# First stage of an attention and mixture-of-experts kernel: one batch per turn, against a pipeline over three batches

## The diff under test

Stage one becomes a pipeline over batches. A turn now holds the four chunks of batch b, the projections, rotation and routing of batch b + 1, the moments and normalisation of batch b + 2, and the norming of the output of batch b - 1, interleaved chunk by chunk. There is a turn before the first one, with no chunks, and a tail behind the last, with the norming alone; the last turn but one has no normalisation, and the last no projections. The rotation pairs neighbouring partitions (the columns of Wq and Wk are reordered on the host), and the swap is made by two transfers from `qs` to `qswap` on SP's queue instead of the shuffle. The normalisation is two passes on ACT in place of DVE's. The 32 PE transposes and their 8 copies are replaced by a store of the normalised rows to DRAM (`normed_rows`) and four transposing transfers back. `x16`, `xT` and `qkT` have two buffers; to make room `qs` and `og` lie in `stage`, and the scaled Wo is parked in DRAM and loaded at the start of stage three. The four roots of a batch are taken at once. Expert loads and zero rows of SP stand behind the stores of the last batch.

```diff
-SWAP = [(i + HD // 2) % HD for i in range(HD)]
+PAIRED = [i // 2 + (HD // 2) * (i % 2) for i in range(HD)]
...
 def pass_a_order():
 
-    order = [("qk", u) for u in range(2, 6)] + [("rank", 0)] + [("qk", u) for u in range(6, 2 * NG)]
-    order += [("v", 0), ("gate", 0), ("gate", 1), ("v", 1), ("gate", 2), ("gate", 3), ("v", 2)]
+    order = []
     for c in range(TPB):
         if c < TPB - 1:
             order += [("kt", c)]
         order += [("sc", c, h) for h in range(HQ)]
         if c == 0:
-            order += [("v", TPB - 1)]
-        if c == TPB - 1:
-            order += [("xh", 0), ("xl", 0), ("xh", 1), ("xl", 1)]
-        if c == TPB - 1:
-            order += [("xh", 2), ("xl", 2), ("xh", 3), ("xl", 3)]
+            order += [("rt", 0)]
+        order += [("qk", 2 * c), ("rb", c)]
+        if c == 1:
+            order += [("rank", 0)]
         if c:
             order += [("ms", c - 1)]
         order += [("o", c)]
-        if c:
-            order += [("rb", c - 1)]
         if c < TPB - 1:
             order += [("kv", c)]
-    return order + [("small", 0), ("ms", TPB - 1), ("qk", 0), ("rb", TPB - 1), ("rt", 0),
-                    ("qk", 1)]
+        order += [("qk", 2 * c + 1)]
+        if c == TPB - 1:
+            order += [("ms", c)] + [("gate", g) for g in range(NG)]
+        order += [("v", c)]
+    return order + [("small", 0)]
 
...
 def ahead(stage):
 
-    return int(stage[0] in ("xh", "xl", "small", "rt") or stage[0] == "qk" and stage[1] < 2)
+    return {"small": 2, "rt": 1, "qk": 1, "rank": 1, "v": 1, "gate": 1, "rb": -1}.get(stage[0], 0)
...
+            def store_x(r, j):
+                wait(sp, "xhi_ready", r, j + 1)
+                wait(sp, "xlo_ready", r, j + 1)
+                apart(sp)
+                sp.dma_start(row_d[bass.ds(r[0] * SEQ + (r[1] * SEQ + j * P), P), :],
+                             x16[:, r[1] % 2, j, :]).then_inc(S(f"row_out{j}"), 16)
...
+            def turn_x(r, j):
+                if j == 0:
+                    filled(sp, r, "v", TPB - 1, row=-2)
+                    apart(sp)
+                    wait(sp, "xT_out", r, -16 * TPB)
+                    apart(sp)
+                wait(sp, f"row_out{j}", r, 16)
+                apart(sp)
+                sp.dma_start_transpose(
+                    xT[:, r[1] % 2, :, :, j * P:(j + 1) * P].rearrange("p a c n -> p (a c) n"),
+                    row_d[bass.ds(r[0] * SEQ + (r[1] * SEQ + j * P), P), :]).then_inc(S("xT_ready"), 16)
+
...
+            def swap(r, u):
+                wait(sp, "qs_ready", r, u + 1)
+                apart(sp)
+                wait(sp, "qk_ready", r, u - 1)
+                apart(sp)
+                for a_ in range(2):
+                    sp.dma_start(qswap[a_:P:2, u % 2, :], qs[1 - a_:P:2, u % 2, :]).then_inc(S(f"swap_in{u % 2}"), 16)
...
+            def turn_of_a(base, par, own=True, nxt=True, third=True):
+                prev, row, following, after = ((base, par + d) for d in (-1, 0, 1, 2))
+                if third:
                     for j in range(TPB):
+                        load_x(after, j)
+                if own:
+                    load_raw(row)
                 for c in range(TPB):
+                    if c == 2 and third:
+                        store_x(after, 2)
+                        store_x(after, 3)
                         for j in range(TPB):
+                            turn_x(after, j)
+                    if nxt:
+                        swap(following, 2 * c)
+                    if c == 1 and third:
+                        store_x(after, 0)
+                        store_x(after, 1)
+                    if c == 3 and third:
+                        for j in range(TPB):
+                            store_columns(after, j)
+                    if nxt:
+                        swap(following, 2 * c + 1)
+                    if own:
+                        store_o(prev, c)
+
+            turn_of_a(0, -1, own=False)
+            with sp.Fori(0, NB // 2 - 1) as g:
+                turn_of_a(g * 2, 0)
+                turn_of_a(g * 2, 1)
+            turn_of_a(NB - 2, 0, third=False)
+            turn_of_a(NB - 2, 1, nxt=False, third=False)
+            for c in range(TPB):
+                store_o((NB - 1, 0), c)
+            wait(sp, "raw_max", (NB - 1, 0), 3)
+            load_expert(0)
+            load_expert(1)
+
+            sp.wait_ge(counts_ready, 1)
+            for e in range(E):
+                n = sp.value_load(count_i[0:1, e:e + 1], min_val=0, max_val=NTOK)
+                sp.dma_start(xg[bass.ds(n + e * REG, P), :], zeros[:, :]).then_inc(zero_rows, 16)
...
-            def high(r, j):
+            def normalize(r, j):
+                wait(act, "shift_ready", r, j + 1)
                 if j == 0:
+                    wait(act, "scattered", r, -16 * TPB * TOPK)
+                act.activation(x16[:, r[1] % 2, j, 0:DM], x_t[:, j, :], ACT.Identity, scale=rstd[:, j:j + 1],
+                               bias=shift_x[:, j:j + 1]).then_inc(S("xhi_ready"), 1)
+                act.activation(x_t[:, j, :], x_t[:, j, :], ACT.Identity, scale=rstd[:, j:j + 1],
...
+            def turn_of_a(base, par, own=True, nxt=True, third=True):
+                prev, row, following, after = ((base, par + d) for d in (-1, 0, 1, 2))
+                for c in range(TPB):
+                    if own:
+                        widen(prev, c)
+                    if c == 1 and third:
+                        normalize(after, 0)
+                        normalize(after, 1)
+                    if nxt:
+                        silu_qk(following, 2 * c)
+                    if c == 0 and nxt:
+                        exponents(following)
+                    if c == 1 and nxt:
+                        rank_read(following)
+                    if c and own:
+                        sums_read(row, c - 1)
+                    if c == 1 and third:
+                        normalize(after, 2)
+                        normalize(after, 3)
+                    if own:
+                        high_o(prev, c)
+                        squares(row, c)
+                    if nxt:
+                        silu_qk(following, 2 * c + 1)
+                    if c == 1 and nxt:
+                        gate_high(following)
+                    if c == TPB - 1:
+                        if own:
+                            sums_read(row, c)
+                            roots(row)
+                        if nxt:
+                            for g in range(NG):
+                                gates(following, g)
+                        if third:
+                            gate_read(after)
+                    if nxt:
+                        values(following, c)
+
...
+            def rotate(r, u):
+                p = r[1] % 2
+                wait(dve, f"swap_in{u % 2}", r, 32 * (u // 2 + 1))
+                apart(dve)
+                dve.tensor_tensor(qswap[:, u % 2, :], qswap[:, u % 2, :], T("sin"), ALU.mult).then_inc(S("sin_done"), 1)
+                wait(dve, "sin_done", r, u + 1)
+                wait(dve, "cos_done", r, u + 1)
+                if u == 0:
+                    filled(dve, r, "o", TPB - 1, row=-2)
+                dve.tensor_tensor(qkT[:, p, u, :], qcos[:, u % 2, :], qswap[:, u % 2, :],
+                                  ALU.add).then_inc(S("qk_ready"), 1)
...
+            def turn_of_a(base, par, own=True, nxt=True, third=True):
+                prev, row, following, after = ((base, par + d) for d in (-1, 0, 1, 2))
                 for c in range(TPB):
+                    if c == 0:
+                        if own:
+                            rotate(row, 2 * NG - 1)
+                    elif nxt:
+                        rotate(following, 2 * c - 1)
+                    if own:
+                        if c < TPB - 1:
+                            decayed_keys(row, c)
+                        for h in range(HQ):
+                            masked(row, c, h)
+                    if c == 0 and nxt:
+                        logits(following)
+                    if c == 1 and third:
+                        moments(after, 2)
+                        moments(after, 3)
+                    if c == 2 and nxt:
+                        g_low(following)
+                        place(following)
+                    if c == 3 and own:
+                        magnitudes(row)
+                    if own:
+                        normed(prev, c)
+                        gated(row, c)
+                        if c < TPB - 1:
+                            new_state(row, c)
+                        if c < TPB - 2:
+                            decay_state(row, c + 1)
+                        low_o(prev, c)
+                    if c == 0 and nxt:
+                        choose(following)
+                    if nxt:
+                        rotate(following, 2 * c)
+                    if c == 0 and third:
+                        moments(after, 0)
```

(17 more changed lines are left out.)

1002 lines of the change are left out of this document (441 added, 561 removed).

## The computation

```python
xn = _layernorm(x, axis=-1)                       # (x - mean) / sqrt(var + 1e-5), x is 8 x 512 x 512
s = _L0_attn_ref(xn, Wq, Wk, Wv, Wo, Wg1, Wg2, norm_weight)
g = _silu(_L0_ffn_ref(xn, gate_w, Wg, Wu, Wd, sWg, sWu, sWd, shared_gate_w))
x = x + s * g
...
# _L0_attn_ref, 16 heads of 32, chunks of 128 rows
q, k = rotate(silu(xn @ Wq)), rotate(silu(xn @ Wk)); v = xn @ Wv
# rotate: [x1 * cos - x2 * sin, x1 * sin + x2 * cos] on the halves x1, x2 of each head
scores = einsum('bthd,bshd->bhts', qi, ki) * D[None]      # per chunk; D decays and masks
o = scores @ vi + (qi * decay_q) @ S
S = lam_C * S + (ki * decay_k)^T @ vi
o = o * sigmoid(xn @ Wg1 @ Wg2); o = o * rsqrt(mean(o * o) per head + 1e-6) * norm_weight
s = o @ Wo
# _L0_ffn_ref: softmax over 16 experts, the best 4 of each row, weights scaled to sum 1
mixed = sum_e comb[:, e] * (silu(xn @ Wg[e]) * (xn @ Wu[e])) @ Wd[e]      # plus a shared expert with its gate
```

## Where the time went without the edit

| what | value |
|---|---|
| time, median of 3 runs | 1376.82 us (1374.13 to 1378.38) |
| the profiled execution, its own time | 1375.65 us |
| its span, first to last instruction | 1373.9 us |
| granted TensorE clock, mean | 0.89 of full speed |
| busy over the span: PE, DVE, POOL, ACT | 76%, 65%, 51%, 29% |
| stage one, from the first rotation to the first expert weights | 49.7 to 757.2 us |
| one turn of it | 88.8 us |

### One profiled run, no edit

The page is one execution under the profiler, slowest core; times in us unless marked ns, Lnnn a source line. Parts: engine busy times, 40 slices in busy tenths (PEclk is TensorE's granted clock), DMA queues, the critical chain, the costliest instruction groups (busy, mean ns, idle before and its releaser), DMA issues.

```text
span 1373.9 us, 30170 instructions
## 1 busy us (share of the span) xinstructions
PE 1050.7 (76%) x8852; PEld 642.9 (47%) x8853; DVE 894.1 (65%) x1888; ACT 392.3 (29%) x826; POOL 699.7 (51%) x706
## 2 busy tenths in 40 slices
PE   1786878768688587686866778778999996877776
PEld 1254354454454445434435555445666664444342
DVE  6784966858658677596685344434555552999996
ACT  2333424334243333342322211111222221322231
POOL 3163452543715526246152599999700003788886
PEclk9997979979789798797977799989999998999998
DMA  7321234114322233123325899999999997899996
GB/s 258 115 100 66 96 130 126 65 76 122 130 71 83 113 122 120 55 84 137 92 96 222 174 240 260 219 206 250 223 232 223 222 231 265 300 317 313 311 305 221
DMA packets 286718, 240.17 MB, mean 175 GB/s; under 512 B 197296, under 2 KB 217520, under 8 KB 286544
## 3 DMA queue, kind: packets, MB, share of 16 engines
q1 hardware_dynamic: 241856, 122.91, 33.6%
q0 software_dynamic: 24080, 78.92, 17.7%
q10 hardware_dynamic: 20736, 37.76, 9.6%
HBM read 100.86 MB, written 100.93 MB: 147 GB/s over the span
## 4 chain that ended last, share of the span: by engine, by line
PE 29%; DVE 19%; issue 18%; POOL 16%; SPq 8%; DMA 5%; ACT 3%; DVEq 1%; POOLq 0%; ACTq 0%
PE bank L470 20%; POOL stage L800 7%; SPq L593 6%; POOL expert_rows L711 5%; DVE qsin L1212 5%; DMA xTc<-expert_rows 4%; DVE qswap L1209 3%; PE bank L1755 3%; DVE probs L1317 2%; POOL res L811 2%; SPq L590 2%; PE bank L1735 1%; PE bank L1748 1%; DVE qkT L1218 1%; PE bank L1726 1%
## 5 line engine op out<-in xcount | busy, mean ns | idle before, releaser
L470 PE MATMUL bank<-we,xTc 128*128 (+1 forms) x2112 | 280.0, 285 | 59.1 <-DMA xTc<-expert_rows 32.7
L470 PEld LDWEIGHTS bank<-we,xTc 128*128 128x128 f16 x2112 | 202.1, 101 | 166.2 <-issue 126.8
L800 POOL DMA_INDIRECT stage<-expert_outputs,idx x128 | 137.4, 1073 | 195.7 <-DVE idx L1528 161.2
L702 POOL TENSOR_TENSOR qcos<-qs,tab 128x512 f32<-128x512 f32 x64 | 84.1, 1318 | 259.6 <-ACT qs L870 148.8
L1495 DVE SCALAR_TENSOR_TENSOR hf<-bank,csc,sg 128x128 f32<-128x128 f32 x176 | 61.3, 349 | 224.2 <-ACT sg L1006 224.2
L1006 ACT ACTIVATE sg<-bank,inv_x 128x128 f32<-128x128 f32 x176 | 64.7, 368 | 451.1 <-PE bank L470 451.1
L711 POOL DMA_INDIRECT expert_rows<-x,slots x128 | 124.3, 971 | 71.8 <-issue 38.0
L470 PE MATMUL bank<-we,h 128*128 (+1 forms) x528 | 147.2, 389 | 0.1
L470 PE MATMUL bank<-w_o,oT_d 128*128 128x512 f16 x384 | 93.7, 396 | 48.0 <-DVE prod L1551 29.2
L1755 PE MATMUL bank<-probs,v_sb 128*32 128x128 f32 x1024 | 50.0, 357 | 80.1 <-DVE probs L1317 80.1
L1537 DVE SCALAR_TENSOR_TENSOR acc<-stage,w_all,acc 128x512 f32<-128x512 f32 x128 | 103.2, 806 | 11.1 <-DVE acc L1537 2.5
(11 more groups left out here) (183 smaller groups left out, 1734.1 us busy)
## 6 DMA issues: line engine op xcount, KB each, us to landing
expert_outputs<-y_sb ACTq DMA_DIRECT2D x144, 256.0 KB, 2.6
x_t<-in_x_dram SPq DMA_DIRECT2D x32, 256.0 KB, 5.9
row_columns<-xT SPq DMA_DIRECT2D x32, 256.0 KB, 3.6
normed_attention<-oT SPq DMA_DIRECT2D x32, 256.0 KB, 2.0
xTc<-row_columns SPq DMA_DIRECT2D x32, 256.0 KB, 4.6
oT_d<-normed_attention SPq DMA_DIRECT2D x32, 256.0 KB, 4.2
x_d<-in_x_dram SPq DMA_DIRECT2D x32, 256.0 KB, 5.0
out_dram<-res SPq DMA_DIRECT2D x32, 256.0 KB, 4.0
```

The source lines that it names most:

```text
L470: last = eng.matmul(dst, lhsT, rhs, start=(n == 0), stop=(n == len(pairs) - 1))
L702: pool.tensor_tensor(qcos[:, u % 2, :], qs[:, u % 2, :], T("cos"), ALU.mult).then_inc(S("cos_done"), 1)
L800: pool.indirect_dma_start(out=ygat[:, k, n, :], out_offset=None, in_=yg, in_offset=bass.IndirectOffsetOnAxis(ap=idx[:, k, n:n + 1], axis=0 ...
```

## Measured

The edit saved 6.6% of the run time.

The changed kernel takes 1281.24 us (median of 4 runs, 1272.63 to 1284.12) against 1375.47 for the kernel before in the same comparison: a ratio of 0.934, 95% interval 0.927 to 0.941. 1272 was forecast, within 1225 to 1350. The profiled execution took 1283.77 us with a span of 1282.1; all readings of the changed kernel are of it, held against the span of 1373.9 before.

The account below looks back on a forecast made before the run. Waits held the turn, no engine filling it. 97 + 402 + 63 + 40 + 15 + 31 = 648 put stage two 109 us earlier; stage three's load cost 4, giving 1270 profiled, 1272 us forecast, range 1225 to 1350.

Parts of the forecast that it names:

- eighth and norming: End of stage one: 40 us for the last turn, including 7 for tables and a rotation, then 15 for norming.
- The mechanism: Stage one's turns: overlapping neighbouring batches lets PE fill the turn, which falls by 21.8 us to 67.
- Six turns: Full turns of stage one: 67 us each from PE's work 56, waits 5 and clock 5, together 402.
- The turn ahead of the first: Eight units without chunks, after setup: 33 us at best, 57 at worst, 44 taken, ending at 97.
- The swap: Two transfers before each rotation: landing taken at 2.0 to 2.6 us, second issue some 0.5, costing nothing.
- The slack of 0.6 us: Odd unit's rotation ahead of chunk masks: a swap landing in 2.0 us ends 0.6 ahead of need.
- The rule that a us beyond the slack costs four a turn: Swaps ahead of masks: each us of landing beyond 2.6 costs four us a turn.
- push that swap by up to 7: Chunk 2 on SP's queue: transposing transfers, once cover is gone, delay swap 4 by up to 7 us, once a turn.
- Turns coupled more than laid out: Rival on stage one: waits of 1.5 to 3 us per chunk, turns 72 to 80, 1307 to 1362 us; chance 0.13.
- Swaps queued: Rival: swaps behind loads and transposing transfers land 3.3 us late twice a turn; turn 73.6, about 1318 us; chance 0.10.
- The rival on the slower side: Rival: swaps land late; break-even at 6.4 us average landing, turns 15 longer; with 12 us, 1533; chance 0.09.
- The closing lies bare: End of stage one: SP's loads and zero blocks, formerly beside chunks, stand uncovered behind the last stores, 31 us.

## Looking back

### Why the prediction was right, and where it was off

| piece | predicted, us | measured, us |
|---|---|---|
| first full turn starts | 97 | 106.2 |
| six full turns | 402 | 421.7 |
| seventh | 63 | 63.2 |
| eighth and norming | 55 | 47.7 |
| SP's closing | 31 | 23.7 |
| stage two starts | 648 | 662.6 |
| stages two and three, longer by | 4 | 2.8 |

**The mechanism is the one forecast.** Work of neighbouring batches overlaps, a turn falls by 18.5 us (21.8 was forecast), and PE becomes the engine that fills it. PE's work was put at 56, with 5 more for the clock: it is 59.4 to 62.6 at clocks of 0.86 to 0.93, DVE 51.0 to 52.3 (53 forecast), ACT some 32.5 (33), POOL 40 to 43 (45 with gaps).

**Six turns, 19.7 us too short.** Two terms were missed. The waits of a turn were put at 5 us; where the clock was 0.93 they were 9.3 (68.92 less 59.58). The places were named: DVE late for chunk 1's masks (1.4 us; measured 2.2), and ACT's high part behind the normalising passes (2.8; measured 3.0). Around this standing still PE's granted clock falls from 1.00 in the 9 us before to a mean of 0.62 from 354 to 363 us, partly the lower of its two levels:

```profile
354.00:363.00 9.00, 7.39 (x107) 4.46 (x108) 7.69 (x26) 1.26 (x2) 1.98 (x2) 0.62 0.98 177
```

The run with those passes later shows this term, 2.8 us a turn. The start of a turn, up to 2.9 us for the last rotation, wasn't in the sum. And the jumps weren't in it at all: the loop's body is two turns now, and behind a jump back DVE stands still for 3.7 to 4.0 us and PE for 3.0 to 3.8.

**The turn ahead of the first, 8 us too short.** 44 us were put, 57 at worst, from 53 on, where DVE would be free for the rotations. DVE is done with setup at 54.2 and the turn ends at 106.2: 52 us, near the upper end. From PE's first product at 46.0 it is 60. The sum charged 2.5 us for a swap. DVE in fact waited 24.3 us for six of them, up to 7.2, since swaps 2 and 3 stand behind ACT's normalising passes, swap 4 behind the transposing loads and swap 7 behind 1 MB of row columns. With no chunks beside it nothing covers that.

```profile
DVE qswap L1263 <- DMA qswap<-stage: 24.3, 6, 7.2
```

**The swap was priced rightly where nothing stands ahead of it.** Landing was taken at 2.0 to 2.6, with some 0.5 for the issue. Swap 5 in the turn from 317.50 is waited for: from the end of its silu at 364.25 to DVE's sine at 367.08 it is 2.8 us with its issue, and swaps 3 and 5 of all full turns, where they are waited for, have 2.8. The slack of 0.6 us wasn't there for swap 3, for which DVE waits 0.8 in each turn. The rule that a us beyond the slack costs four a turn gave 2 to 6 for the run with added transfers, and 4.1 came out, 2.7 for each us by which a swap was later. That the transposing loads "push that swap by up to 7" is also what happened, 7.8; what it costs is passed on to swap 5, and the run that takes it away gains nothing.

**Two rivals in part.** Turns coupled more than laid out: four of them are at 67 to 69, two at 73 to 74. Swaps queued, though not the two that were named: swap 0, behind the turn's loads, has time to spare, but swap 7, behind 1 MB of row columns, is read 5.8 to 6.9 us after its silu in the turns that don't end at a jump, and DVE waits 1.8 to 2.8 us for it. The rival on the slower side needed landings of 6.4 us on average and turns 15 us longer; DVE waits 4.1 us for swaps in the turn shown.

**The closing lies bare, as said,** from 638.90 to 662.60, but is 7 us shorter than put: the address reads with zero blocks took 16.9 us and not 23.46. The eighth turn with the norming was overestimated by as much: its four chunks took 32 us and the norming 16, about as put, but the 7 us added for tables and a rotation lie in the seventh turn. These two made up for half of the 28.9 us by which the first turn's start and the six turns were too short. That the total is nearer than its terms is luck.

### What to carry to other kernels

When work of neighbouring batches is laid side by side, add up each engine's work, then go through each engine's order and ask at every wait what stands behind it; the sum of work was right to 3%, and the small waits were put at half of what they were. Moving a block of transfers within a queue only pays if nothing on the path stands behind its new place: in the three runs that put it elsewhere the wait went to another swap. What is moved to the end of a stage as a whole lies bare there; here it could be dealt out over the last turn. And where a stage that an edit doesn't touch varies by 20 us, the edit is read in its own stage.
